# Attention stage of a fused eight-layer kernel: q and k of all heads projected beside v, and stacked by transfers

## Chip, cores and metric

One core of one Trainium2 chip runs the whole program. The metric is the device time of one execution in microseconds; the kernel before was run three times.

## The reference, cut to what matters

The program is a chain of layers on x of shape (4, 512, 256) in fp32: a mixture of experts (8 experts), a state-space layer, the same experts again, a second mixture of experts (32 experts), attention, and the second experts once more. Each has a layer norm ahead of it and is added to x. The change touches the attention only:

```python
mixed = x @ Wqkv.T                  # x: normalised rows, (512, 4, 256)
q, k, v = mixed split per head      # 16 heads of 16 columns
scores = (q * norm) @ k.T           # per batch and head, 512 x 512
probs = softmax(scores)
out = (probs @ v) @ Wproj.T + bproj
```

## The kernel before

All matrix products with fp32 accuracy are made of values split into a rounded part ("hi") and a remainder ("lo"), and three products hi x hi, hi x lo, lo x hi (`PASSES`, `product`, line 73; its matmuls show as L76).

`attention` (line 1270) has three stretches, each a `Stage` with barriers at its end. The first normalises x and writes its transpose `xT` (hi and lo). The second (name `atw`) transposes Wqkv and Wproj on TensorE (`atw_W`, `atw_Wp`), splits them on ScalarE (hi, L1372 to L1378) and VectorE (lo, L1404 to L1410), and projects v of all 16 token tiles into `v_all` (PSUM banks `atw_V`, copied by ScalarE, L1381). wq and wk are kept in a layout of 64 columns a head, blocks (0, 1, 3) of 16 filled and block 2 zero.

The third (name `atm`) is the loop. Its unit is a pair of heads of one batch: 4 batches x 8 pairs = 32 pairs, each of 8 units (2 heads x 4 tiles of 128 rows). For a pair there are four streams, shifted against each other:

- project (L1525): 6 matmuls for q and 6 for k make psQ and psK, 128 rows of 512 tokens: for each of two heads a stack of 64 rows. ScalarE rounds them to `q_hi` and `k_hi` (L1630, L1635), VectorE makes the stacks `q_stack` and `k_stack` (L1681, L1686) by subtracting the rounded part where a mask column says so. A q stack holds (hi, hi, 0, lo) and a k stack (hi, lo, 1 or 0, hi), so that one matmul with 64 rows gives all three products.
- score (S, L1538) and row maximum (L1664) on VectorE; then the negated maxima are put in columns (L1670, L1672), transposed by TensorE (L1547) and added to the q stack (`q_shifted`, L1677).
- scoreT (T, L1557), the shifted scores transposed; ScalarE forms exp twice, `probs` (L1616) and its rounded form `probs_hi` (L1617); GpSimd forms `probs_lo` (L1497).
- values (C, L1568), two matmuls with the value rows of the pair, a block of ones beside them for the sums; ScalarE reads them (L1624, L1625), VectorE inverts and normalises (L1694, L1698), ScalarE and VectorE split the context (`ctx_hi` L1640, `ctx_lo` L1702), and `output` (L76, `atm_Q`) multiplies with Wproj and adds to x (L1709).

The value rows of a batch stand in `v_batch`, which GpSimd fills for the next batch, pair by pair (`fill`, L1486 and L1488), out of `v_all`. The order on every engine is written out by hand in its `step(b, n)`: in step n TensorE does T of pair n + 1, S of pairs n + 2 and n + 3, projects pair n + 4 and makes C of pair n + 1 three units behind T. The steps -4 to 2 fill the pipeline; steps 3 to 10 are a hardware loop over the first three batches (`whole`), and are written out for the last batch, where `there` drops what belongs to a batch after it. PSUM is full: one bank for Q, one for K, two each for S, T and C. T of a unit waits until ScalarE has read T two units before, S until VectorE has reduced S two units before, and the probabilities have a ring of 4 (`RING`).

## Time and profile before

| | us |
|---|---|
| runs shown, median (lowest, highest) | 3049.7 (3047.41, 3055.34) |
| the profiled execution, its own time | 3055.75 |
| its span | 3054.0 |
| busy: PE, DVE, ACT, POOL | 2763.7, 2027.5, 1359.9, 1391.6 |
| mean granted TensorE clock | 0.939 |

The attention lies between about 2059 and 2552 us of the span. The profile names engines PE (TensorE matmul), PEld (weight load), DVE (VectorE), ACT (ScalarE), POOL (GpSimd) and SP (SyncE, which only issues transfers here). A row gives the time of an instruction; in the order of time, what stands in brackets is how long the engine was idle before it, and what ended that. PEclk is the clock that TensorE was granted, as a share of 2.4 GHz.

### The profile page before, as it was taken

The numbers are of one execution on the slowest core, as the hardware profiler recorded it, in microseconds if no ns is written. First come the engines' busy times: TensorE is split into PE (matmuls) and PEld (weight loads), VectorE is DVE, ScalarE is ACT, GpSimd is POOL, SyncE is SP. The second block draws the span as 40 slices with busy tenths as digits, with TensorE's granted clock in tenths as the row PEclk, the third lists the DMA queues.
The fourth block names the chain that finished last, engine by engine and source line by source line (L and its number), as shares of the span: only waits on it lengthen the run. The fifth ranks groups of instructions, "written<-read, shape, count | busy, mean of one in ns | idle before, by whom it ended". The sixth has DMA issues, their size and how long they took to land. (4 is left out here: it accounts for less than half of the span.)

```text
span 3054.0 us, 47284 instructions
## 1 busy us (share of the span) xinstructions
PE 2763.7 (90%) x14144; PEld 1961.3 (64%) x14144; DVE 2027.5 (66%) x3579; ACT 1359.9 (45%) x3256; POOL 1391.6 (46%) x1434
## 2 busy tenths in 40 slices
PE   5997399999999999489948999997999997899998
PEld 2664267767677777256626888885455544688887
DVE  5321689989899999522245666655788885566665
ACT  2221356656556665312222222225989894222222
POOL 1332266767677777333322131304888884122220
PEclk7999599999999999699978999998999997899999
DMA  6111300000000000421132232210000001223221
GB/s 232 42 43 48 65 14 1 14 15 1 15 14 14 1 14 1 155 78 42 41 96 64 79 93 77 77 41 14 1 1 0 1 0 40 68 78 93 77 78 63
DMA packets 143859, 144.50 MB, mean 47 GB/s; under 512 B 64765, under 2 KB 106270, under 8 KB 143590
## 3 DMA queue, kind: packets, MB, share of 16 engines
q1 hardware_dynamic: 131942, 119.17, 12.9%
q0 software_dynamic: 7488, 18.63, 2.0%
q10 hardware_dynamic: 4224, 4.19, 0.4%
q8 instruction: 100, 1.64, 0.2%
q14 instruction: 105, 0.86, 0.1%
HBM read 126.72 MB, written 17.05 MB: 47 GB/s over the span
## 5 line engine op out<-in xcount | busy, mean ns | idle before, releaser
L1497 POOL TENSOR_TENSOR atm_probs_lo<-atm_probs,atm_probs_hi 128x512 fp32r<-128x512 f32 x256 | 329.5, 1311 | 73.9 <-ACT atm_probs_hi L1617 73.5
L556 POOL TENSOR_TENSOR f_e_g_hi<-f_e_raw_g,zero 128x768 fp32r<-128x768 f32 x16 | 24.5, 1531 | 575.9 <-PE f4x_O L76 244.5
L2127 POOL TENSOR_TENSOR ssmm_mix<-ssmm_decay,ssmm_cb 128x512 f32<-128x512 f32 x128 | 189.7, 1482 | 190.5 <-DVE ssmm_decay L2388 177.4
L2365 DVE SCALAR_TENSOR_TENSOR ssmm_conv<-ssmm_padded,ssm_conv_w_x,ssmm_conv 128x512 f32<-128x512 f32 x198 | 211.2, 1067 | 48.6 <-ACT ssmm_conv L2297 46.3
L1664 DVE TENSOR_REDUCE atm_row_max<-atm_S 128x1 f32<-128x512 f32 x256 | 168.4, 678 | 15.4 <-PE atm_S L1538 15.0
L1616 ACT ACTIVATE atm_probs<-atm_T 128x512 f32<-128x512 f32 x256 | 154.1, 602 | 43.1 <-PE atm_T L1557 41.9
L1617 ACT ACTIVATE atm_probs_hi<-atm_T 128x512 fp32r<-128x512 f32 x256 | 155.0, 606 | 0.0
L2388 DVE TENSOR_TENSOR_SCAN ssmm_decay<-ssmm_ps_decay,head_delta 128x512 f32<-128x512 f32 x128 | 154.9, 1210 | 0.0
L2234 PEld LDWEIGHTS ssmm_ps_y<-ssmm_xdt,ssmm_mix 128*128 128x128 f32 x1024 | 127.3, 195 | 32.9 <-issue 32.9
L601 ACT ACTIVATE f6x_h_hi<-f6x_h 128x512 fp32r<-128x512 f32 x96 | 60.6, 632 | 191.6 <-DVE f6x_h L695 191.6
L601 ACT ACTIVATE f4x_h_hi<-f4x_h 128x512 fp32r<-128x512 f32 x96 | 60.6, 632 | 191.5 <-DVE f4x_h L695 191.5
L2234 PE MATMUL ssmm_ps_y<-ssmm_xdt,ssmm_mix 128*128 128x64 f32 x1024 | 141.7, 283 | 0.0
L699 DVE TENSOR_TENSOR f6x_h_lo<-f6x_h,f6x_h_hi 128x512 fp32r<-128x512 f32 x96 | 81.6, 850 | 79.3 <-ACT f6x_h_hi L601 79.3
L699 DVE TENSOR_TENSOR f4x_h_lo<-f4x_h,f4x_h_hi 128x512 fp32r<-128x512 f32 x96 | 81.6, 850 | 78.7 <-ACT f4x_h_hi L601 78.7
L1557 PE MATMUL atm_T<-atm_q_shifted,atm_k_stack 64*128 64x512 f32 x256 | 129.5, 506 | 3.9 <-ACT atm_probs_hi L1617 3.7
L1538 PE MATMUL atm_S<-atm_k_stack,atm_q_stack 64*128 64x512 f32 x256 | 126.2, 495 | 1.8 <-DVE atm_row_max L1664 1.1
L2131 POOL TENSOR_TENSOR ssmm_xdt_decayed<-ssmm_xdt,ssmm_decay 128x256 f32<-128x256 f32 x128 | 125.9, 984 | 0.0
L691 DVE TENSOR_TENSOR f4x_silu<-f_lanes,f4x_silu 128x512 f32<-128x512 f32 x96 | 79.8, 831 | 65.5 <-ACT f4x_silu L598 65.3
L691 DVE TENSOR_TENSOR f6x_silu<-f_lanes,f6x_silu 128x512 f32<-128x512 f32 x96 | 79.8, 831 | 64.9 <-ACT f6x_silu L598 64.7
L2139 POOL TENSOR_TENSOR ssmm_y_sum<-ssmm_y,ssmm_x_skip 128x256 f32<-128x256 f32 x128 | 97.0, 758 | 51.8 <-DVE ssmm_y L2408 32.6
L2333 ACT ACTIVATE ssmm_x_skip<-ssmm_ps_x,ssm_d_skip 128x64 f32<-128x64 f32 x512 | 119.1, 315 | 0.2 <-issue 0.2
L76 PE MATMUL f6x_O<-f_e_d_hi,f6x_h_hi 128*128 128x256 f32 x384 | 109.3, 285 | 1.6 <-DVE x L671 1.3
(664 smaller groups left out, 9013.6 us busy)
## 6 DMA issues: line engine op xcount, KB each, us to landing
f_lanes<-f_weight_rows SPq DMA_DIRECT2D x128, 192.0 KB, 2.8
f_lanes<-f_weight_rows SPq DMA_DIRECT2D x128, 128.0 KB, 2.8
f_w_g<-in_L_ffn_w_dram SPq DMA_DIRECT2D x16, 512.0 KB, 8.6
f_w_u<-in_L_ffn_w_dram SPq DMA_DIRECT2D x16, 512.0 KB, 9.1
f_w_d<-in_L_ffn_w_dram SPq DMA_DIRECT2D x16, 512.0 KB, 10.0
f_lanes<-f_weight_rows SPq DMA_DIRECT2D x128, 64.0 KB, 2.0
f_e_raw_g<-in_L_ffn_wg_dram SPq DMA_DIRECT2D x32, 192.0 KB, 3.2
f_e_raw_u<-in_L_ffn_wu_dram SPq DMA_DIRECT2D x32, 192.0 KB, 3.7
```

The costliest lines, as they stand in the source:

```text
L691: nc.vector.tensor_tensor(sg[j][0:k, :], lanes.tiles[n % lanes.RING][0:k, :], sg[j][0:k, :], ALU.mult)\
L699: nc.vector.tensor_tensor(hr[j][1][0:k, :], hf[j][0:k, :], hr[j][0][0:k, :], ALU.subtract)\
L1497: nc.gpsimd.tensor_tensor(pr[j][1][:, :], pT[j][:, :], pr[j][0][:, :], ALU.subtract)\
L1538: nc.tensor.matmul(psS[u % 2][:, :], qs[j][rows, t * P:(t + 1) * P], ks[j][rows, :], start=True, stop=True).then_inc(s_sc, 1)
L1557: nc.tensor.matmul(psT[u % 2][:, :], ks[n % 4][rows, t * P:(t + 1) * P], q2[n % 2][rows, :], start=True, stop=True).then_inc(s_st, 1)
L1616: nc.scalar.activation(pT[j][:, :], psT[u % 2][:, :], ACT.Exp, scale=HD ** -0.5)
L1617: nc.scalar.activation(pr[j][0][:, :], psT[u % 2][:, :], ACT.Exp, scale=HD ** -0.5).then_inc(s_exp, 1)
L1664: nc.vector.tensor_reduce(mx[n % 2][:, at:at + 1], psS[u % 2][:, :], AX, ALU.max).then_inc(s_mx, 1)
L2127: nc.gpsimd.tensor_tensor(mt[j][:, :, :], lt[j][:, :, :], cb[j][:, :].unsqueeze(1).to_broadcast([P, HG, P]), ALU.mult)\
L2234: last = nc.tensor.matmul(psY[:, h * PD:(h + 1) * PD], mt[j][:, h, :], xdt[j][:, h, :], start=True, stop=True)
L2365: nc.vector.scalar_tensor_tensor(acc[j][0:m, :], xr[j][0:m, t:t + L], w[:, col, t], acc[j][0:m, :], ALU.mult, ALU.add).then_inc(s_cv if k ...
L2388: nc.vector.tensor_tensor_scan(lt[j][:, :, :].rearrange("p h i -> p (h i)"), psA[:, :], delta[:, :], 0.0, ALU.mult, ALU.add).then_inc(s_sc ...
```

## The change

q and k are projected in the second stretch, for all heads of all batches: 16 tiles of [128 x 512], four a batch (q or k, times two halves of the heads), six matmuls each, four tiles ahead of the value tiles and twelve behind. ScalarE rounds each (`hi(t)`), VectorE forms the remainder (`lo(t)`), and SP writes both to internal DRAM tensors `rows` (256 x 2048 for each of q and k, hi and lo; 32 writes of 256 KB). A ring of eight tiles is kept.

In the loop the projection, `q_hi`, `k_hi`, `stack_q` and `stack_k` are gone. SP loads each stack from `rows`: 12 transfers of 16 x 512 (32 KB) a pair, 384 in all; each of the four q and four k stacks has a semaphore of its own. The rows that no transfer fills are set once, by VectorE memsets at the start of the loop stage, which TensorE waits for. The split value rows of all batches are made in the second stretch (`v_rows`, ScalarE hi, VectorE lo), so `fill` and its waits go from GpSimd. `xT` is given back after the second stretch. The batch loop is written out in full, and the waits of the projection's psQ and psK on other streams are gone.

```diff
     with Stage(nc, name) as keep:
-        v_all = keep.sb("v_all", [P, NT, HEADS, HD])
...
+        vb = keep.sb("v_rows", [P, NT, HEADS, 64], F32R)
+        rows = [[nc.dram_tensor(f"{name}_{w}_{q}", (HEADS * HD, T), F32, kind="Internal").ap() for q in ("hi", "lo")]
+                for w in "qk"]
+        s_wr = [keep.sem(f"qk_rows{b}") for b in range(B)]
+        with turned(nc, M), Stage(nc, name + "w") as s:
...
+            @block.sync
+            def _(sp):
+                for t in range(B * TILES):
+                    b, w, half = t // TILES, t % TILES // HALVES, t % HALVES
+                    sp.wait_ge(s_qlo, t + 1)
+                    for q in range(2):
+                        sp.dma_start(rows[w][q][half * P:(half + 1) * P, b * L:(b + 1) * L], tiles[t % (2 * TILES)][q][:, :].bitcast(F32))\
+                            .then_inc(s_wr[b], 16)
...
+                nc.gpsimd.memset(vb[:, :, :, 2 * HD:64].bitcast(F32), 1.0).then_inc(s_ones, 1)
+                pool.wait_ge(s_ones, 1)
...
+                def project(t):
+
+                    b, w, half = t // TILES, (wq, wk)[t % TILES // HALVES], t % HALVES
+                    for k in range(KD):
+                        last = product(nc, psV[t % 2][:, :],
+                                       [a[:, k, 8 * half:8 * half + 8, :].rearrange("p s d -> p (s d)") for a in w],
+                                       [a[:, k, b * L:(b + 1) * L] for a in xT], k == 0, k == KD - 1)
+                    last.then_inc(s_qk, 1)
+
+                for t in range(TILES):
+                    if t >= 2:
+                        pe.wait_ge(s_qlo, t - 1)
+                    project(t)
...
+                for t in range(TILES, B * TILES):
+                    if t < TILES + 2:
+                        pe.wait_ge(s_vout, NT - 1 + t - TILES)
+                    else:
+                        pe.wait_ge(s_qlo, t - 1)
+                    project(t)
...
-                    nc.scalar.activation(values(wv[0], k), columns(k, 2), ACT.Copy)
-                    for w, c in ((wq, 0), (wk, 1)):
-                        for dst in blocks(w[0], k):
-                            last = nc.scalar.activation(dst, columns(k, c), ACT.Copy)
-                    last.then_inc(s_hi, 1)
+                    nc.scalar.activation(pairs(wq[0], k), columns(k, 0), ACT.Copy)
+                    nc.scalar.activation(pairs(wk[0], k), columns(k, 1), ACT.Copy)
+                    nc.scalar.activation(pairs(wv[0], k), columns(k, 2), ACT.Copy).then_inc(s_hi, 1)
...
+                def hi(t):
+                    act.wait_ge(s_qk, t + 1)
+                    if t >= 2 * TILES:
+                        act.wait_ge(s_wr[t // TILES - 2], 2 * TILES * 16)
+                    nc.scalar.activation(tiles[t % (2 * TILES)][0][:, :], psV[t % 2][:, :], ACT.Copy).then_inc(s_qhi, 1)
...
                     act.wait_ge(s_v, t + 1)
-                    nc.scalar.activation(v_all[:, t, :, :].rearrange("p h d -> p (h d)"), psV[t % 2][:, 0:D], ACT.Copy)\
-                        .then_inc(s_vout, 1)
+                    nc.scalar.activation(vb[:, t, :, 0:HD], token_rows(t), ACT.Copy).then_inc(s_vhi, 1)
+                for t in range(TILES, B * TILES):
+                    hi(t)
...
-                dve.wait_ge(s_zero, 1)
+                def lo(t):
+                    dve.wait_ge(s_qhi, t + 1)
+                    nc.vector.tensor_tensor(tiles[t % (2 * TILES)][1][:, :], psV[t % 2][:, :], tiles[t % (2 * TILES)][0][:, :],
+                                            ALU.subtract).then_inc(s_qlo, 1)
...
+                for t in range(NT):
+                    dve.wait_ge(s_vhi, t + 1)
+                    nc.vector.tensor_tensor(vb[:, t, :, HD:2 * HD], token_rows(t), vb[:, t, :, 0:HD], ALU.subtract)\
+                        .then_inc(s_vout, 1)
+                for t in range(TILES, B * TILES):
+                    lo(t)
...
-            vb = s.sb("v_batch", [P, TB, HEADS, 64], F32R)
-            qh = s.sb("q_hi", [P, 512], F32R)
-            kh = s.sb("k_hi", [P, 512], F32R)
...
-                with eng.Fori(0, LAST) as b:
+                for b in range(B):
                     for n in ROUND:
                         step(b, n)
-                for n in ROUND:
-                    step(LAST, n)
...
+            @block.sync
+            def _(sp):
+                for g in range(B * PAIRS):
+                    b, n, j = g // PAIRS, g % PAIRS, g % 4
+                    if n == 0:
+                        sp.wait_ge(s_wr[b], 2 * TILES * 16)
+                    if g >= 4:
+                        sp.wait_ge(s_q2, g - 2)
+                        sp.wait_ge(s_st, (g - 3) * UN)
+                    for stack, landed, sources in ((qs[j], s_qs[j], (rows[0][0], rows[0][0], rows[0][1])),
+                                                   (ks[j], s_ks[j], (rows[1][0], rows[1][1], rows[1][0]))):
+                        for a, source in zip((0, 1, 3), sources):
+                            for h in range(2):
+                                at = 64 * h + HD * a
+                                sp.dma_start(stack[at:at + HD, :].bitcast(F32),
+                                             source[(2 * n + h) * HD:(2 * n + h + 1) * HD, b * L:(b + 1) * L])\
+                                    .then_inc(landed, 16)
...
-                    if b is not LAST and n in ROUND:
-
-                        fill(b + 1, n - 3, b * PAIRS + (n + 6), after=b * HEADS + (2 * n - 4))
-
-                nc.gpsimd.memset(vb[:, :, :, 32:64].bitcast(F32), 1.0)
-                for n in range(PAIRS):
-                    fill(0, n, n + 1)
...
-                def project(b, n, w, first, last):
-
...
                     if u == 0:
-                        pe.wait_ge(s_qs, b * PAIRS + (n + 2))
-                        pe.wait_ge(s_ks, b * PAIRS + (n + 2))
+                        pe.wait_ge(s_qs[j], b * (PAIRS // 4 * 96) + (n // 4 + 1) * 96)
+                        pe.wait_ge(s_ks[j], b * (PAIRS // 4 * 96) + (n // 4 + 1) * 96)
                     pe.wait_ge(s_mx, b * NU + (n * UN + u + 1))
...
-                        pe.wait_ge(s_vb, b * PAIRS + (n + 1))
-                        last = nc.tensor.matmul(psC[h][0:64, :], vb[:, t, n % PAIRS * 2 + h, :], pr[u % RING][q][:, :],
+                        last = nc.tensor.matmul(psC[h][0:64, :], vb[:, (b + n // PAIRS) * TB + t, n % PAIRS * 2 + h, :], pr[u % RING][q][:, :],
...
-                        if there(b, n + 4):
-                            pe.wait_ge(s_qs, b * PAIRS + (n + 6))
...
-                        if there(b, n + 4):
-                            if u in (2, 3):
-                                project(b, n + 4, wq, 3 * u - 6, 3 * u - 4)
-                            if u in (6, 7):
-                                project(b, n + 4, wk, 3 * u - 18, 3 * u - 16)
...
+                pe.wait_ge(s_pads, 1)
...
-                def q_hi(b, n):
...
-                def k_hi(b, n):
...
-                def stack_q(b, n):
...
-                def stack_k(b, n):
...
+                for j in range(4):
+                    for at in (32, 96):
+                        nc.vector.memset(qs[j][at:at + HD, :].bitcast(F32), 0.0)
+                        last = nc.vector.memset(ks[j][at:at + HD, :].bitcast(F32), 0.0)
+                last.then_inc(s_pad, 1)
+                dve.wait_ge(s_pad, 1)
+                for j in range(4):
+                    for at in (32, 96):
+                        last = nc.vector.memset(ks[j][at:at + 2, :].bitcast(F32), 1.0)
+                last.then_inc(s_pads, 1)
...
         with turned(nc, M):
             ffn1(nc, M, "f4", *e_in, y_rows=y_rows)
-            attention(nc, M, "at", *s_in)
+        attention(nc, M, "at", *s_in)
+        with turned(nc, M):
             ffn1(nc, M, "f6", *e_in)
```

Three places of the built program. TensorE in a step of the loop, before, from the transposes of the maxima on (`atm_T` T, `atm_S` S, `atm_C` C):

```order
L1547 MATMUL atm_K<-ident,atm_neg_max_columns 128x128 x4
L1557 MATMUL atm_T<-atm_q_shifted,atm_k_stack 128x512
L1538 MATMUL atm_S<-atm_k_stack,atm_q_stack 128x512
L1568 MATMUL atm_C<-atm_probs_hi,atm_v_batch 64x512
L1568 MATMUL atm_C<-atm_probs_lo,atm_v_batch 64x512
L1557 MATMUL atm_T<-atm_q_shifted,atm_k_stack 128x512
L1538 MATMUL atm_S<-atm_k_stack,atm_q_stack 128x512
L1525 MATMUL atm_K<-xT_hi,at_wk_hi 128x512
L1525 MATMUL atm_K<-xT_lo,at_wk_hi 128x512
L1525 MATMUL atm_K<-xT_hi,at_wk_lo 128x512
L1568 MATMUL atm_C<-atm_probs_hi,atm_v_batch 64x512
L1568 MATMUL atm_C<-atm_probs_lo,atm_v_batch 64x512
```

and now, at the same place:

```order
L1567 MATMUL atm_K<-ident,atm_neg_max_columns 128x128 x4
L1577 MATMUL atm_T<-atm_q_shifted,atm_k_stack 128x512
L1560 MATMUL atm_S<-atm_k_stack,atm_q_stack 128x512
L1586 MATMUL atm_C<-atm_probs_hi,at_v_rows 64x512
L1586 MATMUL atm_C<-atm_probs_lo,at_v_rows 64x512
L1577 MATMUL atm_T<-atm_q_shifted,atm_k_stack 128x512
```

The three projection matmuls between S and C are gone from every such unit.

SP in the loop stage, the loads of the first pair of heads, where before it had nothing:

```order
L1533 DMA atm_q_stack<-at_q_hi 16x512 x4
L1533 DMA atm_q_stack<-at_q_lo 16x512 x2
L1533 DMA atm_k_stack<-at_k_hi 16x512 x2
L1533 DMA atm_k_stack<-at_k_lo 16x512 x2
L1533 DMA atm_k_stack<-at_k_hi 16x512 x2
```

Twelve transfers now stand before the first S of every pair.

VectorE at the end of the second stretch and the start of the third, and then the last memsets of the pads with the first row maxima:

```order
L1447 TENSOR_TENSOR at_qkT_lo<-atw_V,at_qkT_hi 128x512 x4
L1454 TENSOR_TENSOR at_v_rows<-atw_V,at_v_rows 128x16x16 x16
L1447 TENSOR_TENSOR at_qkT_lo<-atw_V,at_qkT_hi 128x512 x12
L41 UNCONDITIONAL_BRANCH
L1657 UNCONDITIONAL_BRANCH
L1720 MEMSET atm_q_stack 16x512
L1721 MEMSET atm_k_stack 16x512
```

```order
L1720 MEMSET atm_q_stack 16x512
L1721 MEMSET atm_k_stack 16x512
L1726 MEMSET atm_k_stack 2x512 x8
L1662 TENSOR_REDUCE atm_row_max<-atm_S 128x1 x8
L1668 TENSOR_SCALAR atm_neg_max_columns<-atm_row_max 128x2x4
```

VectorE now has 32 remainders in the second stretch, and 16 memsets of 16 x 512 (eight times the two rows above) and 8 of 2 x 512 ahead of its first row maximum.

## Rows read from the trace of the kernel before

**Rows 1.** Busy time by stretch (us, engines, PEclk = granted clock): value projection; one batch.
```profile
2086.00:2101.00 15.00, 13.74 (x95) 13.53 (x94) 0.45 (x1) 6.17 (x16) 2.40 (x2) 0.83 0.00 1
2226.00:2330.00 104.00, 100.63 (x429) 52.73 (x427) 88.08 (x135) 92.90 (x179) 87.75 (x80) 1.00 0.00 1
```

**Rows 2.** Order of time on TensorE: start us, us, engine, line, operation.
```profile
2263.67 0.50 PE L1557 MATMUL atm_T<-atm_q_shifted,atm_k_stack 64*128 64x512 f32 x1
...
2264.71 0.50 PE L1557 MATMUL atm_T<-atm_q_shifted,atm_k_stack 64*128 64x512 f32 x1
...
2266.49 0.50 PE L1557 MATMUL atm_T<-atm_q_shifted,atm_k_stack 64*128 64x512 f32 x1
```

**Rows 3.** Groups by line, 2226 to 2330, ScalarE and GpSimd: busy, mean ns.
```profile
L1635 ACT ACTIVATE atm_k_hi<-atm_K,at_one_k 128x512 fp32r<-128x512 f32 x8 | 5.5, 693 | 0.0
L1630 ACT ACTIVATE atm_q_hi<-atm_Q 128x512 fp32r<-128x512 f32 x8 | 4.9, 617 | 0.0
L1640 ACT ACTIVATE atm_ctx_hi<-atm_ctx 128x512 fp32r<-128x512 f32 x4 | 2.5, 633 | 0.0
...
L1497 POOL TENSOR_TENSOR atm_probs_lo<-atm_probs,atm_probs_hi 128x512 fp32r<-128x512 f32 x64 | 82.5, 1314 | 14.8 <-ACT atm_probs_hi L1617 14.8
```

**Rows 4.** Order of time on ScalarE: first exponentials of pairs, and k_hi.
```profile
2123.34 0.60 ACT L1616 ACTIVATE atm_probs<-atm_T 128x512 f32<-128x512 f32 x1 [2.68 <-PE atm_T L1557]
...
2223.44 0.60 ACT L1616 ACTIVATE atm_probs<-atm_T 128x512 f32<-128x512 f32 x1 [1.25 <-PE atm_T L1557]
...
2485.91 0.60 ACT L1616 ACTIVATE atm_probs<-atm_T 128x512 f32<-128x512 f32 x1 [1.26 <-PE atm_T L1557]
...
2499.36 0.60 ACT L1616 ACTIVATE atm_probs<-atm_T 128x512 f32<-128x512 f32 x1 [1.25 <-PE atm_T L1557]
...
2500.33 0.69 ACT L1635 ACTIVATE atm_k_hi<-atm_K,at_one_k 128x512 fp32r<-128x512 f32 x1
2500.90 0.61 ACT L1616 ACTIVATE atm_probs<-atm_T 128x512 f32<-128x512 f32 x1
...
2510.77 0.60 ACT L1616 ACTIVATE atm_probs<-atm_T 128x512 f32<-128x512 f32 x1 [0.39 <-PE atm_T L1557]
```

**Rows 5.** Order of time, weight preparation and value projection.
```profile
2084.24 1.08 DVE L1407 TENSOR_TENSOR at_wk_lo<-atw_W,at_wk_hi 128x256 fp32r<-128x256 f32 x3
...
2085.37 0.29 PEld L76 LDWEIGHTS atw_V<-atw_wv_hi,xT_hi 128*128 128x128 f32 x1 [4.32 <-DVE at_wk_lo L1407]
...
2099.78 0.38 ACT L1381 ACTIVATE at_v_all<-atw_V 128x256 f32<-128x256 f32 x1 [0.33 <-PE atw_V L76]
```

**Rows 6.** Order of time, start of the loop stage.
```profile
2100.85 1.80 POOL L1503 MEMSET atm_v_batch<- 128x2048 f32 x1 [12.60 <-POOLq L44]
...
2109.53 0.46 PE L1538 MATMUL atm_S<-atm_k_stack,atm_q_stack 64*128 64x512 f32 x1 [0.72 <-issue]
...
2120.38 1.28 DVE L1664 TENSOR_REDUCE atm_row_max<-atm_S 128x1 f32<-128x512 f32 x2
...
2122.80 0.50 PE L1557 MATMUL atm_T<-atm_q_shifted,atm_k_stack 64*128 64x512 f32 x1
```

**Rows 7.** Busy time by stretch, then order on TensorE, end of the last batch.
```profile
2499.40:2510.80 11.40, 10.16 (x43) 4.55 (x43) 9.66 (x17) 10.91 (x22) 9.26 (x8) 1.00 0.00 0
2521.00:2537.00 16.00, 16.00 (x35) 6.67 (x34) 3.17 (x4) 12.34 (x23) 12.14 (x11) 0.51 0.00 0
...
2523.99 0.79 PE L1557 MATMUL atm_T<-atm_q_shifted,atm_k_stack 64*128 64x512 f32 x1
...
2525.76 0.79 PE L1557 MATMUL atm_T<-atm_q_shifted,atm_k_stack 64*128 64x512 f32 x1
```

**Rows 8.** DMA issues: count, KB each, median us to landing; one issue on SP.
```profile
out_dram<-x SPq DMA_DIRECT2D x1, 2048.0 KB, 7.5
ssm_raw_bc<-in_L_attn_W_in_dram SPq DMA_DIRECT2D x18, 32.0 KB, 2.8
...
2553.59 0.46 SPq L1245 DMA_DIRECT2D f6s_s_raw_g<-in_L_ffn_sg_dram  x1
```

More of the change, by code:

```diff
@@ L1304, in attention @@
             bias = s.sb("bias", [P, D])
-            s_w, s_p, s_b, s_zero, s_pad = (s.sem(n) for n in ("w", "p", "b", "zero", "pad"))
-            s_tw, s_tp, s_hi, s_lo, s_v, s_vout, s_mask, s_bias = (
-                s.sem(n) for n in ("tw", "tp", "hi", "lo", "v", "v_out", "mask", "bias"))
+            s_w, s_p, s_b, s_pad = (s.sem(n) for n in ("w", "p", "b", "pad"))
+            s_tw, s_tp, s_hi, s_lo, s_v, s_vhi, s_vout, s_bias, s_ones = (
+                s.sem(n) for n in ("tw", "tp", "hi", "lo", "v", "v_hi", "v_out", "bias", "ones"))
             def loads(sp):
@@ L1433, in attention @@
             psC = [s.ps(f"C{j}") for j in range(2)]
-            (s_zero, s_vb, s_q, s_k, s_qh, s_kh, s_qs, s_ks, s_sc, s_mx, s_mc, s_mt, s_q2, s_st, s_exp, s_pv, s_cu, s_rc,
+            s_qs, s_ks = ([s.sem(f"{n}_stack{j}") for j in range(4)] for n in "qk")
+            s_pad, s_pads = s.sem("pad"), s.sem("pads")
+            (s_zero, s_sc, s_mx, s_mc, s_mt, s_q2, s_st, s_exp, s_pv, s_cu, s_rc,
              s_ctx, s_chi, s_clo, s_o, s_x) = (s.sem(n) for n in (
-                 "zero", "vb", "q", "k", "qh", "kh", "qs", "ks", "score", "max", "maxcols", "maxT", "q2", "scoreT",
+                 "zero", "score", "max", "maxcols", "maxT", "q2", "scoreT",
                  "exp", "pv", "raw_ctx", "recip", "ctx", "ctx_hi", "ctx_lo", "o", "x"))
-            s_chain, s_pool_passed, s_vhi, s_plo = (s.sem(n) for n in ("chain", "pool_passed", "v_hi", "probs_lo"))
+            s_chain, s_plo = (s.sem(n) for n in ("chain", "probs_lo"))
             UN = 8
@@ L1510, in _ @@
             def _(pe):
-                def project(b, n, w, first, last):
-                    if first == 0:
-                        pe.wait_ge(s_qs if w is wq else s_ks, b * PAIRS + (n + 1))
-                        if w is wq and n - 4 in ROUND:
-                            pe.wait_ge(s_x, b * PAIRS + (n - 6))
-                        if w is wk and n >= 2:
-                            pe.wait_ge(s_q2, b * PAIRS + n)
-                    toks = bass.ds(b * L + n // PAIRS * L, L)
-                    at = n % PAIRS
-                    for p in range(first, last + 1):
-                        k, (i, j) = p // 3, PASSES[p % 3]
-                        lhs = w[i][:, k, 2 * at:2 * at + 2, :, :].rearrange("p h a d -> p (h a d)")
-                        done = nc.tensor.matmul((psQ if w is wq else psK)[:, :], lhs, xT[j][:, k, toks],
-                                                start=p == 0, stop=p == 5)
-                    if last == 5:
-                        done.then_inc(s_q if w is wq else s_k, 1)
                 def score(b, n, u):
@@ L1645, in step @@
                             exp(b, n + 1, u)
-                        if u == 0 and there(b, n + 3):
-                            k_hi(b, n + 3)
                         if u == 2 and chunk_at(b, n - 1):
                             context_hi(b, (n - 3) // 2)
-                        if u == 4 and there(b, n + 4):
-                            q_hi(b, n + 4)
                         if u in (1, LAG + 1) and there(b, n):
@@ L1716, in step @@
                             row_max(b, *score_at(n, u))
-                        if u == 0 and there(b, n + 3):
-                            stack_k(b, n + 3)
                         if u == 1 and chunk_at(b, n - 1):
@@ L1724, in step @@
                             context_lo(b, (n - 3) // 2)
-                        if u == 6 and there(b, n + 4):
-                            stack_q(b, n + 4)
                         if u == 7 and chunk_at(b, n + 1):
@@ L1737, in _ @@
                 dve.sem_inc(s_q2, 1)
-                dve.sem_inc(s_qs, 1)
-                dve.sem_inc(s_ks, 1)
                 dve.sem_inc(s_x, 1)
```

75 lines of the change are left out of this document (21 added, 54 removed).

## The prediction

> **What bounds the kernel now.** The change touches one stage of a long chain of stages, so I read first the busy time by stretch, to find what the attention stage waits for. In its batch loop [rows 1] TensorE is busy for 100.63 of 104 us, ScalarE for 92.90, VectorE for 88.08 and GpSimd for 87.75. Busy time can overstate a pipelined TensorE, so the order of time on it comes next [rows 2]: from one atm_T matmul to the next it is 1.04 us in a unit of T, S and two C matmuls, and 1.78 us in a unit that also holds three projection matmuls. TensorE goes from one matmul straight to the next; it is the bound. ScalarE has an idle gap once a pair of heads, before its first exponential, which TensorE ends: 1.25 us before 2223.44, 1.26 before 2485.91 [rows 4].
>
> The reader should keep the length of a pair: from 2223.44 to 2485.91 lie 20 pairs [rows 4], 13.12 us each. The first 8 took 100.10 us (2123.34 to 2223.44), the one from 2485.91 to 2499.36 took 13.45, and the next, from 2499.36 to 2510.77, 11.41.
>
> **Term 1, the pairs.** The change takes 12 projection matmuls a pair from TensorE (four units of 1.78 become 1.04 [rows 2]: 3.0 us), k_hi and q_hi from ScalarE (693 and 617 ns [rows 3]), both stack instructions from VectorE, and both fills from GpSimd. What TensorE alone would need is 13.1 - 3.0 = 10.1 us. So ScalarE becomes the bound, and the trace holds a preview: the pair at 2499.36 belongs to a step of the last batch that no longer projects or fills (pair n + 4 is not there). It took 11.41 us, with one k_hi left in it that held the next exponential back by 0.57 (2500.33 to 2500.90 [rows 4]). That gives 10.84. Every second pair also has a ctx_hi of 0.63 [rows 3], about 0.52 from start to start: 0.26 a pair, so 11.1. I take 11.2, because the next pair of the preview lacks most of its S matmuls. Inside that figure stands a gap of 0.39 us, before 2510.77 [rows 4], which stays: ScalarE waits for the first T of the next pair behind the output projection. Gain: the first 8 pairs 100.1 - 4 x 10.4 - 4 x 11.2 = 13.7 (the first four have no output projection, six matmuls of 256 columns, about 0.8); the next 20, 262.5 - 224 = 38.5; the one at 2485.91, 2.2; the preview pair 0.6. **Sum -55 us.** Bounds: GpSimd, which after an exponential forms probs_lo in 1.31 us, 8 times a pair [rows 3], 10.5 us at most; so with ScalarE's gap gone a pair would take 10.7, 14 us better. Above, half of the gain per pair lost to engines near their limit together (12.2): 28 us worse.
>
> **Term 2, projecting beforehand.** Now the value projection starts at 2085.37, released by the last at_wk_lo [rows 5]. The weight preparation falls from 7 to 3 instructions for each k on ScalarE and VectorE; 8 fewer of about 0.33 us on VectorE (three took 1.08 [rows 5]) and no mask instructions: 3 us earlier. Then come 16 tiles of six 512-column matmuls. At the upper clock three such matmuls cost 0.74 (1.78 - 1.04), a tile 1.48. With two PSUM banks the chain matmuls, hi (0.6), lo (0.7), next matmuls costs 2.8 with no wait in it for two tiles, less than TensorE's 2.96, so 1.48 a tile. The clock was low for the start of this stretch (granted 0.83 over 15 us [rows 1]: (1 - 0.83) x 2 x 15 = 5 us at 1.2 GHz), so the first four tiles cost 5.9 + 2.5 = 8.4. The 16 value tiles took 14.8 (2085.37 to 2100.2 [rows 5]), without the low clock 12.3 or 0.77 a tile; with a VectorE remainder in the chain I take 0.85. Stretch: 8.4 + 16 x 0.85 + 12 x 1.48 + 1.4 for the last hi and lo + 0.9 for two issues = 42.1, against 14.8 now. **Sum +24 us** (42.1 - 14.8 - 3). Writes: 8.4 MB, two of 256 KB a tile. The kernel's last one, 2048 KB, lands after 7.5 us [rows 8], 280 GB/s with the landing in it. If the writes keep the pace of the tiles (524 KB in 1.48 us, 354 GB/s) they cost nothing; at half that pace the tile ring waits 2 us and the first stack loads queue behind 7 us of writes: bound +9, taken 0. The ones of v_rows and the bias addition, on GpSimd, are hidden under the longer TensorE stretch.
>
> **Term 3, filling the pipeline.** From the first instruction of the loop stage (2100.85) to the first S (2109.53) it is 8.7 us [rows 6]. Now the first S waits for two things: 12 stack loads issued on SP, and the pads, 16 VectorE memsets of 16x512 and 8 of 2x512. An issue takes 0.46 us of SP, and 32 KB land after 2.8 [rows 8]: 12 x 0.46 + 2.8 = 8.3 us. VectorE's memsets appear nowhere in the trace. The nearest row is a pair of its 512-element reductions, 1.28 us for two, 0.6 apart [rows 6]: 24 x 0.6 = 14.4. A lower bound is 0.2 each, where the loads decide at 8.3; an upper one 0.68 each. I take 0.6: **+6 us** (-0.3 to +8). From first S to first T it was 13.3 us, with projections and stack instructions between; now 13 row maxima at 0.62, a max_columns, a shift and the transposes, some 9.3: **-4 us**. TensorE was nearly idle before, so its first units run at 1.2 GHz: **+3 us**, if the clock rises as it did at 2085.
>
> **Term 4, in the loop, costed at nothing.** SP issues 12 loads a pair, 5.5 us of its time out of 11; SP has nothing else here. The stack of pair g is free when the T matmuls of pair g - 4 are done, and S of pair g starts a whole step and three units later, about 15 us; issue and landing need 8.3. Cover 6 us a pair; only if landing took 9 us instead of 2.8 would S be late, and then VectorE's maxima, and T two steps behind. The writing-out of the batch loop: the pair at 2485.91 already stands in the batch that is written out, and it took 13.45 where the looped ones took 13.12 on the mean [rows 4], so nothing is gained. The Trainium skill, "Runtime: NRT & Kernel Launch", section "Instruction fetch mechanics", says that a taken branch breaks sequential fetching and costs a stall; no row here shows one, and I add no gain for it.
>
> **The sum** is -55 + 24 + 6 - 4 + 3 = -26 us. The profiled execution took 3055.75 us (span 3054.0), 6 above the median of 3049.7: it would become 3029.8, and the median 3023.7. **Forecast 3024 us**, chance 0.58. Its own range, from the better pair (-14) to a pair of 11.6 (+12) with slow pads and writes in part, is 3010 to 3042.
>
> **Rival A, the engines hold each other up** (0.12). A pair stays at 12.3: ring of four probabilities, two T banks, GpSimd at 10.5 and ScalarE at 10.7 of it. For it: TensorE waits in the preview pair for ScalarE. Against: that pair took 10.84 with all these waits in it. Price 29 x 1.1 = +32: 3056, no difference.
>
> **Rival B, the clock stays down at the start of the loop** (0.17). This ends slower. While S matmuls alone run, paced by VectorE, TensorE is loose, and the clock is at 1.2 GHz when the loop begins; with the projections gone, T, S, C, C follow each other with weight loads between. The trace has the case [rows 7]: from 2521 to 2537, with neither projections nor S, the granted clock is 0.51 although TensorE's rows fill 16.00 of 16.00 us, and a unit took 1.77 (2523.99 to 2525.76). Before it fell there, the engine had been loosely used; it did not rise for the whole stretch. With S (512 columns at 1.2 GHz, 0.43) a unit is 2.2, a pair 17.6 and its transposes about 1, or 8 us over the new pair without output. Four pairs, until the first output projection, make 33 less the 3 already counted: -26 + 30 = +4, 3054. A whole batch of eight makes +66 - 3: 3087. It turns the sign from the fourth pair on. Against: in the preview pair the clock stayed at 1.00 [rows 7] with the same four matmuls a unit, so once up it holds. Chance 0.07 for about four pairs, 0.10 for more. The Trainium skill, "TensorE: Matmul & The Clock Gate", section "What's actually happening", holds that an engine kept busy is released to its full clock; by that the loop would start low and rise at once, and the sum stays 3024. The stretch of rows 7 speaks against taking a full busy row for enough.
>
> **Rival C, writes and stack loads are late** (0.07): +9, 3033; still faster. **Rival D, the bound moves to GpSimd and the pads are quick** (0.06): -14 - 6, 3004. That the change doesn't do what it says: the order of the built program shows it does.
>
> **How the numbers follow.** 0.3% of the time, 9 us, is about what a measurement can tell. Faster by more: forecast 0.58 (less its upper edge, 0.01), C 0.07, D 0.06: 0.70. Within: A 0.12, B's four pairs 0.05, the edge: 0.14. Slower: the rest of B and of A: 0.16. The range 3004 to 3058 leaves out B's longer forms and half of A and D.
>
> **What the profile would show.** Right: pairs of 11.0 to 11.4 from exponential to exponential; ScalarE without k_hi and q_hi, idle 0.4 a pair; no S waiting for a DMA; the projecting stretch near 42 us; first S some 14.5 us into the stage, behind VectorE memsets. Wrong: granted clock near 0.5 in the first pairs (B); ScalarE gaps ended by TensorE that itself waits for probs_lo (A); S waiting for q_stack transfers (C).

## The result, and the profile after

| | median us (lowest, highest) |
|---|---|
| before, 7 runs | 3050.06 (3047.41, 3059.38) |
| after, 7 runs | 3038.18 (3035.58, 3041.1) |
| ratio, 95% interval | 0.9953 (0.9942, 0.9964) |

The change makes the kernel faster, by 12 to 14 us, about half of the 26 that were forecast. The profiled execution took 3038.18 us with a span of 3036.3, against 3054.0.

The loop first. Busy time by stretch (us, then PE, PEld, DVE, ACT, POOL, granted clock, DMA share, GB/s), in the changed kernel:

```profile
2300.00:2400.00 100.00, 86.12 (x378) 38.91 (x376) 86.67 (x136) 95.82 (x184) 93.26 (x72) 1.00 0.13 36
```

Beside [rows 1] TensorE has come down from 97% to 86%, and ScalarE has gone up to 96%. In the order of time on ScalarE a pair has one gap left, the 0.37 us that the prediction expected to stay; a ctx_hi stands in every second pair:

```profile
2497.87 0.60 ACT L1628 ACTIVATE atm_probs<-atm_T 128x512 f32<-128x512 f32 x1 [0.37 <-PE atm_T L1577]
...
2502.20 0.63 ACT L1642 ACTIVATE atm_ctx_hi<-atm_ctx 128x512 fp32r<-128x512 f32 x1
...
2509.43 0.60 ACT L1628 ACTIVATE atm_probs<-atm_T 128x512 f32<-128x512 f32 x1 [0.36 <-PE atm_T L1577]
```

First exponentials follow each other in 10.64, 10.34, 10.52, 10.34 us for the first four pairs and then in 11.56 and 10.86 by turns, 11.21 on the mean, to the end.

Now the place where the time was lost, the weight preparation. Order of time on VectorE, GpSimd and TensorE:

```profile
2075.99 16.24 DVE L1432 COPY atw_w_proj_twice<-atw_w_proj 128x256 f32<-128x256 f32 x4 [0.72 <-PEq L44]
2092.15 0.41 DVE L1438 TENSOR_TENSOR atw_wq_lo<-atw_W,atw_wq_hi 128x256 fp32r<-128x256 f32 x1
...
2075.95 6.93 POOL L1338 MEMSET at_v_rows<- 128x8192 f32 x1 [7.89 <-POOLq L44]
2082.96 8.92 POOL L1342 TENSOR_TENSOR x<-x,atw_bias 128x4096 f32<-128x4096 f32 x1
...
2094.27 0.80 PE L76 MATMUL atw_V<-xT_hi,atw_wq_hi 128*128 128x512 f32 x1
```

VectorE's four small copies into w_proj_twice, for which TensorE waits, last 16.24 us. They begin 0.04 us behind GpSimd's memset and end 0.35 us behind its bias addition. The view of this tile gives the single ones, first before the change and then after (minimum, median, maximum in ns):

```profile
L1397 DVE COPY atw_w_proj_twice<-atw_w_proj x4: 409/473/474, 2077.9 to 2079.0; 128x256 f32<-128x256 f32 x4
```
```profile
L1432 DVE COPY atw_w_proj_twice<-atw_w_proj x4: 273/3655/8886, 2076.0 to 2091.9; 128x256 f32<-128x256 f32 x4
```

The first of the four took 7.03 us (to the end of the memset), the second 0.27, the third 8.89 (to the end of the addition), the last 0.28. So the first projection stands at 2094.27, where 2082.4 was expected.

The pace of the projecting stretch, order of time on TensorE: the first value tile, one that waits for a remainder, and the first projection tile behind them:

```profile
2101.69 0.39 PE L76 MATMUL atw_V<-atw_wv_hi,xT_hi 128*128 128x256 f32 x1
...
2104.99 0.38 PE L76 MATMUL atw_V<-atw_wv_hi,xT_hi 128*128 128x256 f32 x1 [0.22 <-DVE at_v_rows L1454]
...
2117.27 0.40 PE L76 MATMUL atw_V<-xT_hi,atw_wq_hi 128*128 128x512 f32 x1
```

The start of the loop stage, GpSimd, VectorE and TensorE (16 memsets on VectorE before the last group; the S group's idle time names its releaser):

```profile
2138.62 0.52 POOL L1547 MEMSET atm_neg_max_columns<- 128x512 f32 x1 [46.74 <-POOLq L44]
...
2138.79 0.48 DVE L1720 MEMSET atm_q_stack<- 16x512 f32 x1 [1.85 <-PEq L44]
...
2148.16 4.88 DVE L1726 MEMSET atm_k_stack<- 2x512 f32 x8 [0.16 <-DVE atm_k_stack L1721]
...
2153.09 0.80 PE L1560 MATMUL atm_S<-atm_k_stack,atm_q_stack 64*128 64x512 f32 x2 [17.52 <-DVE atm_k_stack L1726]
...
2163.93 0.62 PE L1577 MATMUL atm_T<-atm_q_shifted,atm_k_stack 64*128 64x512 f32 x1
```

Transfers, 2090 to 2200: count, KB each, median us to landing:

```profile
at_q_hi<-at_qkT_hi SPq DMA_DIRECT2D x8, 256.0 KB, 2.3
...
atm_k_stack<-at_k_hi SPq DMA_DIRECT2D x27, 32.0 KB, 1.8
```

A ledger of the two profiled executions, each step from rows of both ([rows 4 to 6] and those above):

| step | before | after | difference | forecast |
|---|---|---|---|---|
| start of the first value tile, or projection | 2085.37 | 2094.27 | +8.9 | -3 |
| from there to the loop stage's first instruction | 15.5 | 44.4 | +28.9 | +27.3 |
| to the first S | 8.7 | 14.5 | +5.8 | +6 |
| to the first T | 13.3 | 10.8 | -2.4 | -4 + 3 |
| first exponential of pair 0 to that of pair 30 | 387.4 | 333.3 | -54.2 | -55 |
| from there to the end of the span | 543.2 | 538.4 | -4.8 | 0 |

### The profile page after: what moved, and what is told of

It reads as the page before. It is cut to its first block and busy times, and to the rows that moved or that the text cites. A ratio compares the mean times of both kernels' runs of the same rounds, so it can differ in the third digit from the quotient of the medians.

```text
span 3036.3 us, 45681 instructions
## 1 busy us (share of the span) xinstructions
PE 2688.8 (89%) x13856; PEld 1902.7 (63%) x13856; DVE 2026.6 (67%) x3558; ACT 1333.8 (44%) x3200; POOL 1374.1 (45%) x1362
## 5 line engine op out<-in xcount | busy, mean ns | idle before, releaser
L1586 PE MATMUL atm_C<-atm_probs_hi,at_v_rows 128*64 128x512 f32 x256 | 113.8, 444 | 16.5 <-ACT atm_raw_ctx L1637 11.9
L1577 PEld LDWEIGHTS atm_T<-atm_q_shifted,atm_k_stack 64*128 64x128 f32 x256 | 47.5, 185 | 127.5 <-ACT atm_probs_hi L1629 97.9
```

The source lines that it names most:

```text
L1577: nc.tensor.matmul(psT[u % 2][:, :], ks[n % 4][rows, t * P:(t + 1) * P], q2[n % 2][rows, :], start=True, stop=True).then_inc(s_st, 1)
```

## The experiments

Each ratio is to the kernel before, with its 95% interval; the change itself is 0.9953. Rows of experiments are of their own profiled executions.

**1. GpSimd's long instructions behind the copies.**
```
             def _(pool):
+                pool.wait_ge(s_pad, 1)
                 nc.gpsimd.memset(vb[:, :, :, 2 * HD:64].bitcast(F32), 1.0).then_inc(s_ones, 1)
```


> The change with one wait added: GpSimd's memset of the ones in v_rows and its bias addition start only when VectorE has finished its four copies into w_proj_twice. In the changed kernel those four copies took 16.24 us (before the change 1.60), from 2075.99, and ended with GpSimd's bias addition. Theory H (the two long GpSimd instructions hold VectorE's copies): the copies take 1.6 us again, the first projection starts at 2082 instead of 2094.27, and the time falls by 12 us against the changed kernel, to a ratio of 0.9914 with the kernel before (the change itself: 0.9953). Rival L (the copies are late for another reason, such as their data or a new order on VectorE): they take 10 us or more still, and the ratio stays within 0.002 of 0.9953. A third way, M: the copies are quick, but the projections then share VectorE and the SBUF with the running memset and bias addition (16 us) and lose half of it again: 0.9935.

Measured: 0.9909 (0.9896, 0.9922), 3024.66 us. The tile's view and the first projection:

```profile
L1433 DVE COPY atw_w_proj_twice<-atw_w_proj x4: 285/287/294, 2077.6 to 2078.2; 128x256 f32<-128x256 f32 x4
...
2082.50 0.50 PE L76 MATMUL atw_V<-xT_hi,atw_wq_hi 128*128 128x512 f32 x1 [0.65 <-DVE atw_wv_lo L1441]
```

The copies are down to 0.29 us each, and one wait, with no work taken away, returns 0.0044 of 3050, 13 us. From the first copy to the first projection it is 4.9 us instead of 18.3. The reading H holds and L falls. M falls too: the same two instructions, now beside the first projections, cost nothing that shows. The Trainium skill, "SBUF — State Buffer", section "SBUF: two separate sides", says that VectorE and GpSimd share a pair of ports as an exclusive lock, held for a whole instruction by the one that starts first, for a VectorE copy in one of its fast modes against any GpSimd instruction. The trace agrees, with 7.03 us for a copy behind a memset of 6.93.

**2. Only the bias addition behind the copies** (the wait moved to just ahead of it).

> Only GpSimd's bias addition waits for VectorE's copies; the memset of the ones (6.93 us) stays ahead and starts with them. It tells which of GpSimd's two instructions holds what. Theory H: a copy waits until the GpSimd instruction that runs at its time has ended, so one copy takes about 7 us, the other three 0.3 to 0.5 each, all four about 8.2; the first projection starts at about 2086.3 and the ratio is 0.9927. If the memset, which reads nothing, did not hold a copy, they would take 1.6 and the ratio would be 0.9914. If it were the memset alone and not the addition, nothing would change: 0.9953.

Measured: 0.9934 (0.9921, 0.9947). Copies and memset:

```profile
L1433 DVE COPY atw_w_proj_twice<-atw_w_proj x4: 274/280/7031, 2072.5 to 2079.9; 128x256 f32<-128x256 f32 x4
...
2072.47 6.93 POOL L1338 MEMSET at_v_rows<- 128x8192 f32 x1 [7.88 <-POOLq L44]
```

One copy waits for the memset, the three others are free: 7.63 us for all, where 8.2 were forecast. The interval of the ratio touches those of the change and of experiment 1, so this reading rests on the rows. Each of GpSimd's two instructions holds one copy for its own length; the one that writes alone holds no less than the one that also reads.

**3. The same work in quarters.**
```
-                nc.gpsimd.memset(vb[:, :, :, 2 * HD:64].bitcast(F32), 1.0).then_inc(s_ones, 1)
+                for i in range(4):
+                    last = nc.gpsimd.memset(vb[:, 4 * i:4 * i + 4, :, 2 * HD:64].bitcast(F32), 1.0)
+                last.then_inc(s_ones, 1)
```
and the bias addition likewise, over four tiles of tokens at a time.

> GpSimd's memset and its bias addition are each cut into four instructions over a quarter of the tile (about 1.7 and 2.2 us each), with nothing moved or made to wait. Theory H with one copy let through at each boundary between GpSimd's instructions: four copies cost about four pieces of 1.7 us, 7 us in all instead of 16.24, and the ratio is 0.9923. Rival: GpSimd's waiting instruction takes its turn first at each boundary, so the copies still end with the last piece (16 us), 0.9953.

Measured: 0.9920 (0.9907, 0.9933), 0.0033 under the change. The four copies and the four memsets:

```profile
2077.72 7.63 DVE L1436 COPY atw_w_proj_twice<-atw_w_proj 128x256 f32<-128x256 f32 x4 [0.72 <-PEq L44]
...
2077.68 7.32 POOL L1339 MEMSET at_v_rows<- 128x2048 f32 x4 [7.88 <-POOLq L44]
```

7.63 us were forecast as 7. The first copy took 3.65, so it waited over two pieces; the second and third took 1.97 each and came through at the next two boundaries, the last 0.27. From there on GpSimd's instructions follow each other in 1.89 and 2.02 us instead of 1.74. Shorter instructions are thus a remedy in part, 0.0033 of the 0.0044 of experiment 1, where the order can't be changed.

**4. The fixed rows of the stacks shared.** VectorE writes those of stack 0, GpSimd those of stacks 1 to 3, and TensorE waits for one stack at a time.
```
-                for j in range(4):
-                    for at in (32, 96):
...
-                last.then_inc(s_pads, 1)
+                pads(nc.vector, dve, [0], s_pad, s_pads)
...
+                pads(nc.gpsimd, pool, [1, 2, 3], s_padp, s_padsp)
...
+                        if b == 0 and n in (1, 2, 3):
+                            pe.wait_ge(s_padsp, n)
```


> The changed kernel with the fixed rows of the stacks split: VectorE writes those of stack 0 alone (6 memsets, each waiting for the one before), GpSimd, idle then, those of stacks 1 to 3 (18 memsets in a chain), and TensorE waits for them one stack at a time. In the changed kernel the first S came 14.5 us into the loop stage, behind 24 VectorE memsets of 0.585 us from start to start. Theory P (the memsets decide when the first S comes): it comes when the 12 stack loads have landed, 12 x 0.42 + 1.8 = 6.9 us, so 7.6 us sooner, ratio 0.9928. Rival Q: GpSimd's small memsets are slow (1 us or more each) or hold up VectorE's row maxima, and S of pairs 1 to 3 wait for them; half of it is lost, 0.994. Rival R: the loads land late and decide: no change, 0.9953.

Measured: 0.9930 (0.9917, 0.9944). VectorE's first memset and TensorE's first S:

```profile
2140.91 0.48 DVE L1485 MEMSET atm_q_stack<- 16x512 f32 x1 [1.86 <-PEq L44]
...
2147.87 0.80 PE L1573 MATMUL atm_S<-atm_k_stack,atm_q_stack 64*128 64x512 f32 x2 [10.18 <-DMA atm_k_stack<-at_k_hi]
...
2163.06 1.20 DVE L1683 SCALAR_TENSOR_TENSOR atm_neg_max_columns<-atm_row_max,atm_neg_max_columns 128x8 f32<-128x8 f32 x1
```

From VectorE's first memset to the first S it is 7.0 us instead of 14.3, and the releaser is now a transfer. So the memsets had set the first S, and the loads by themselves need 6.9, as reckoned. The last row is the same wait in small: an instruction on 8 columns with two SBUF inputs, 0.17 us elsewhere, takes 1.20 beside GpSimd's probs_lo.

**5. Two more copies a pair on ScalarE.**
```
+                        if u in (3, 6) and there(b, n + 1):
+                            nc.scalar.activation(spare[:, :], wp[0][:, 0:2, :].rearrange("p m n -> p (m n)"), ACT.Copy)
```


> The changed kernel with two more instructions on ScalarE for each pair of heads: copies of 128x512 elements into a tile that nothing reads. A pair has 11.2 us, ScalarE busy for 95.8% of it, with one idle gap of 0.37 a pair. Theory S (ScalarE sets the length of a pair): 2 x 0.48 from start to start, less at most the gap of 0.37, come on top of each of 32 pairs: +0.6 to +0.96 a pair, +19 to +31 us, a ratio of 1.0015 to 1.0055 with the kernel before. Rival G (GpSimd's probs_lo, 93.5% busy, sets it, and ScalarE waits for it): a third of that at most, under +10 us, below 0.9985.

Measured: 1.0029 (1.0013, 1.0046). Pairs take 12.07 and 11.37 by turns, 11.72 on the mean (+0.51), with some of 13.4 to 13.6 among them; ScalarE is busy for 97.75 of 100 us and GpSimd for 87. In all +23 us, inside theory S, but not by ScalarE alone: 0.51 a pair (forecast 0.6 or more) makes 16 us, and the other 7 come from five pairs of 13.4 to 13.6. In each of these a T matmul of 0.64 to 0.79 us stands at the end, at the output projection, for 0.50 elsewhere: the clock had fallen. In the pair that ends at 2299.11 TensorE idled for 1.21 us and then worked without a gap, at a granted 0.57:

```profile
2295.50:2299.50 4.00, 4.00 (x14) 2.35 (x14) 2.60 (x4) 2.70 (x6) 3.67 (x3) 0.57 0.16 44
```

That ScalarE sets the pair still follows: rival G allowed under 10 us.

**6. Four more matmuls a pair on TensorE** (every second S issued twice).

> The changed kernel with four more matmuls on TensorE for each pair: every second S matmul is issued twice in a row, into the same bank. About 0.23 us each, 0.93 a pair, 29 us in all, a third of what the change took away. Theory S (ScalarE sets the length of a pair and TensorE idles for 13% of it, 1.5 us): the pairs stay near 11.2 us, and the time rises by 0 to 6 us (in the filling of the pipeline, where TensorE's clock is low, and where the output projection delays the next T): ratio 0.9953 to 0.9973. Rival T (TensorE's order is still the bound, with idle time that can't be used): +29 us, 1.005.

Measured: 0.9989 (0.9977, 1.0001), 0.0036 above the change: 11 us, more than S allowed (6), far under T (29). The order on ScalarE at the start of a pair:

```profile
2302.34 0.60 ACT L1631 ACTIVATE atm_probs<-atm_T 128x512 f32<-128x512 f32 x1 [0.37 <-PE atm_T L1580]
2302.84 0.59 ACT L1632 ACTIVATE atm_probs_hi<-atm_T 128x512 fp32r<-128x512 f32 x1
2303.62 0.60 ACT L1631 ACTIVATE atm_probs<-atm_T 128x512 f32<-128x512 f32 x1 [0.19 <-PE atm_T L1580]
```

A second gap of 0.19 has come in behind the first, and pairs take 11.79 and 11.10 (+0.23 on the mean, 7 us over 31); the filling and pair 0 (11.85) at the low clock take most of the rest. Of the 0.93 us added to a pair a quarter comes through: TensorE's slack is real, but the rows above suggest that it can't be used next to the output projection, where T is already late.

**7 and 8. Stack loads half a pair and a whole pair later.**
```
-                        sp.wait_ge(s_st, (g - 3) * UN)
+                        sp.wait_ge(s_st, (g - 3) * UN + 4)
```
and `(g - 2) * UN`.

> The changed kernel with SP waiting half a pair longer (four more T matmuls, 5.6 us) before it issues a pair's 12 stack loads. The prediction gave the loads 6 us of cover; from the traces now, S of pair g starts about 15 us after the loads may be issued and they need 12 x 0.42 + 1.8 = 6.9, so the cover is 8 us. Both say: 5.6 us later costs nothing, ratio 0.9953 (within 0.0015). Rival: the loads already land just in time, since their landing grows beside 35 GB/s of other traffic, and S waits: +2 us or more a pair, 1.01 or more.

> The same with SP waiting a whole pair longer (eight more T matmuls, 11.2 us), beyond the cover of 6 or 8 us. S of the pair then waits for its stacks: 11.2 - 8 = 3.2 us late by the traces now (5.2 by the cover that the prediction gave), and TensorE, which takes its work in order, holds the T matmuls behind it. ScalarE has two T banks ahead, about 2 us: so 2 to 4 us a pair for 28 pairs, +55 to +110 us, a ratio of 1.013 to 1.031. Rival (a cover far longer than thought): no change, 0.9953.

Measured: 0.9960 (0.9946, 0.9974) and 1.0212 (1.0188, 1.0235). The first changes nothing, the second costs 79 us. In the second, TensorE in order of time, then its stretch:

```profile
2312.82 0.47 PE L1560 MATMUL atm_S<-atm_k_stack,atm_q_stack 64*128 64x512 f32 x1 [2.18 <-issue]
...
2315.89 0.79 PE L1577 MATMUL atm_T<-atm_q_shifted,atm_k_stack 64*128 64x512 f32 x1
...
2245.00:2340.00 95.00, 79.74 (x295) 36.18 (x295) 70.47 (x106) 78.12 (x146) 73.61 (x57) 0.87 0.12 29
```

TensorE idles 2.2 us before S (the profile names no releaser; "issue" stands there), and after it the clock falls for some matmuls (0.79 for a T of 0.50; granted 0.87). Most pairs take 13.5. So the cover is over 5.6 and under 11.2 us, and it hides the loads entirely as the change has them.

**9. The kernel before with its batch loop written out.**
```
-                with eng.Fori(0, LAST) as b:
+                for b in range(B):
                     for n in ROUND:
                         step(b, n)
-                for n in ROUND:
-                    step(LAST, n)
```


> The kernel before, with only its batch loop written out (four batches in a row instead of a hardware loop over three and a fourth written out); same instructions, same waits. The prediction gave this part nothing. Theory N: a ratio of 1.000, within 0.002. Rival I: the branch or the registers of the loop cost something, a few us each of three times round: 0.997 to 0.998. Rival J: longer code is fetched anew and costs more than it saves: above 1.002.

Measured: 0.9996 (0.9988, 1.0005). Nothing, as the prediction priced it.

**10 and 11. Both mends together; and TensorE kept busy before the first S.**
```
+                for i in range(26):
+                    nc.tensor.matmul(psC[i % 2][:, :], vb[:, 0, 0:2, :].rearrange("p h c -> p (h c)"), tiles[0][0][:, :],
+                                     start=True, stop=True)
                 pe.wait_ge(s_pads, 1)
```


> The change with both mends together: GpSimd's memset and bias addition behind VectorE's copies (alone 0.9909), and the fixed rows of the stacks shared between VectorE and GpSimd (alone 0.9930). The change itself measured 0.9953. They touch two places that follow each other on the path, so they should add: 0.9953 - 0.0044 - 0.0023 = 0.9886, some 3019 us. If the second were hidden by the first (the bias addition now ends later, and GpSimd comes late to the memsets), it would stay at 0.9909.

> The same with 26 matmuls of 512 columns on TensorE between the stages, while the first stack loads are under way (their results are overwritten by the first C matmuls). The prediction took +3 us for TensorE's low clock at the start of the loop; in the changed kernel the granted clock was 0.50 from the first S to about 2171, 18 us, S took 0.79 instead of 0.49. Theory W: with the engine busy until shortly before the first S, the clock is still 1.00 there, S to T takes 9.3 us instead of 10.8, and 2 us are gained on the previous kernel: 0.9880. Rival: with S alone in flight, paced by VectorE's maxima at 0.6 to 0.7 us, the clock falls again, or the extra matmuls run at the low clock and hold up the first S: 0 to +3 us, 0.9886 to 0.9896.

Measured: 0.9886 (0.9872, 0.9899), 3018.65 us, and 0.9885 (0.9871, 0.9898), 3015.77. The mends add, as forecast (0.9886), within the interval. Of the added matmuls, in the second kernel:

```profile
2128.11 7.50 PE L1634 MATMUL atm_C<-at_qkT_hi,at_v_rows 128*128 128x512 f32 x26 [3.24 <-PEq L44]
2135.54 0.49 PE L1574 MATMUL atm_S<-atm_k_stack,atm_q_stack 64*128 64x512 f32 x2
...
2134.00:2140.00 6.00, 4.55 (x16) 2.13 (x14) 3.93 (x7) 0.00 (x0) 4.44 (x9) 1.00 0.25 70
2140.00:2146.00 6.00, 5.32 (x13) 2.65 (x13) 5.30 (x10) 0.15 (x1) 0.00 (x0) 0.60 0.25 71
2146.00:2152.00 6.00, 5.79 (x15) 2.56 (x15) 5.46 (x8) 4.97 (x10) 4.98 (x5) 0.50 0.19 60
```

The clock is 1.00 at the first S and is lost again while S alone is in flight. First S to first exponential falls from 11.45 to 10.3 us, the filler ends 0.4 later than the loads would, and no difference can be measured.

**12. ctx_hi on VectorE.**
```
-                    nc.scalar.activation(cr[m % 2][0][:, :], cx[m % 2][:, :], ACT.Copy).then_inc(s_chi, 1)
+                    nc.vector.tensor_copy(cr[m % 2][0][:, :], cx[m % 2][:, :]).then_inc(s_chi, 1)
```


> The changed kernel with ctx_hi, one copy of 128x512 elements from SBUF to SBUF in every second pair, moved from ScalarE to VectorE. Theory S alone (ScalarE sets the pair): every second pair falls from 11.56 to about 11.0, 15 times 0.5 = 8 us less, 0.9927. Theory H beside it (GpSimd and VectorE hold each other's SBUF instructions): GpSimd runs probs_lo for 93% of the time, so the copy is held until the running one ends (up to 1.3 us) and holds GpSimd's next in turn for 0.3 to 0.6; probs_lo then comes later, and C and the ring of four with it. GpSimd has 0.7 us of idle time a pair to give, so some of the gain is left: 0.993 to 0.9955, and the copy is seen in the trace at 0.8 us or more on the mean, against 0.29 for a copy of 256 elements that was held by nothing.

Measured: 1.0015 (1.0005, 1.0025), 19 us slower than the change; both expectations, which had it no slower, missed. Groups on VectorE from 2200 to 2500 (busy, mean ns), in this kernel:

```profile
L1688 DVE TENSOR_TENSOR atm_ctx_lo<-atm_ctx,atm_ctx_hi 128x512 fp32r<-128x512 f32 x13 | 23.4, 1802 | 0.0
L1679 DVE TENSOR_TENSOR atm_ctx<-atm_raw_ctx,atm_recip 128x512 f32<-128x512 f32 x13 | 20.8, 1599 | 0.0
...
L1684 DVE CAST atm_ctx_hi<-atm_ctx 128x512 fp32r<-128x512 f32 x13 | 12.0, 925 | 0.0
```

and in the changed kernel:

```profile
L1686 DVE TENSOR_TENSOR atm_ctx<-atm_raw_ctx,atm_recip 128x512 f32<-128x512 f32 x14 | 22.4, 1598 | 0.0
...
L1690 DVE TENSOR_TENSOR atm_ctx_lo<-atm_ctx,atm_ctx_hi 128x512 fp32r<-128x512 f32 x13 | 9.1, 698 | 0.0
```

The copy itself is held for as long as forecast (0.93 on the mean). What was left out is the instruction behind it: ctx_lo takes 1.80 instead of 0.70. The same instruction in the two kernels, first in this one, then in the changed one with GpSimd's next probs_lo:

```profile
2307.25 1.80 DVE L1688 TENSOR_TENSOR atm_ctx_lo<-atm_ctx,atm_ctx_hi 128x512 fp32r<-128x512 f32 x1
```
```profile
2301.92 0.68 DVE L1690 TENSOR_TENSOR atm_ctx_lo<-atm_ctx,atm_ctx_hi 128x512 fp32r<-128x512 f32 x1
2302.13 1.62 POOL L1545 TENSOR_TENSOR atm_probs_lo<-atm_probs,atm_probs_hi 128x512 fp32r<-128x512 f32 x1 [0.17 <-ACT atm_probs_hi L1629]
```

In the changed kernel ctx_lo starts as one probs_lo ends (2301.96), in the 0.17 us that GpSimd waits for ScalarE, whose exponentials ctx_hi has just delayed; it is not held, and holds the next probs_lo instead, 1.62 us for 1.32. Without ctx_hi on ScalarE the next probs_lo stands there at once, and ctx_lo waits until it has ended. So 2.0 us are put on VectorE in every second pair to save 0.5 on ScalarE. VectorE, busy for 91.74 of 100 us, runs from 2301.07 to 2321.08 without a gap, ScalarE waits 1.90 us for the next pair's first T, and 11.56 turns into 12.55. Four pairs took 13.7 to 14.1, again with a T of 0.75 to 0.79 us at their end, some 5 of the 19 us.

## Why the prediction was half right

**Term 1, the pairs: right.** 11.2 us were taken and 11.21 measured, the first four 10.46 for 10.4, in all -54 for -55. That ScalarE is the new bound is shown by experiment 5, where its added work comes through but for the gap, and by experiment 6, where only a quarter of TensorE's does. Rivals A and D fall by the length of the pair.

**Term 2, projecting beforehand: the failed step.** Its stretch came out near the forecast, in part by luck: from the first projection to the end of the last remainder 42.7 us, and 1.7 more until the next stage begins, 44.4 for a forecast of 42.1 and the 0.7 that lay between the stages before. Inside it the first four tiles took 7.4 us for 8.4, the value tiles 15.6 for 13.6, since TensorE waits for a remainder at every second tile, and the other twelve 18.3 for 17.8. The writes cost nothing (2.3 us to landing), and no S in the loop waited for a load (experiment 7), so rival C did not come.

What failed is the start of it, "3 us earlier", and the sentence that hid the cost: the ones of v_rows and the bias addition "are hidden under the longer TensorE stretch". They lie under it in time, but only from 2094 on; before that they stand beside VectorE's copies, and it is VectorE that they hold up, and through it TensorE. The first projection came 8.9 us later instead of 3 earlier, 11.9 us off; experiment 1 gets 13 back by moving nothing but their start, and arrives at 0.9909, where the forecast was 3024 of 3050, 0.9915. The step asked whether GpSimd had time, not what its instructions stand beside.

In the kernel before the same addition also ran in this stage, but it started at 2079.33 when the copies, from 2077.91 to 2079.5, were as good as done; the change removed 1.0 us of small VectorE instructions ahead of the copies and put a memset of 6.93 us in the place of eight short ones. The trace of before held a hint of the price: in its loop the multiplication into ctx took 1.62 to 1.74 us and the subtraction into ctx_lo, of the same shape, 0.68.

```profile
L1698 DVE TENSOR_TENSOR atm_ctx<-atm_raw_ctx,atm_recip x12: 1620/1705/1737, 2200.2 to 2488.9; 128x512 f32<-128x512 f32 x12
...
L1702 DVE TENSOR_TENSOR atm_ctx_lo<-atm_ctx,atm_ctx_hi x12: 680/682/683, 2204.9 to 2493.6; 128x512 fp32r<-128x512 f32 x12
```

**Term 3, the filling: right in size.** First S 14.5 us into the stage (14.4 forecast), VectorE's memsets 0.60 us from start to start on the mean (0.6). Three VectorE memsets do stand in the trace of before, where the prediction says none, but of 1 to 16 elements a partition, 0.06 to 0.07 us; they would not have given the size. First S to first T took 10.8 for 9.3, the low clock in it; by this estimate the 3 us for the clock were too many by some 1.5.

**Term 4, the loads and the written-out loop, at nothing: right** (experiments 7, 8 and 9). The cover is nearer 8 us than 6, as landing took 1.8 and not 2.8.

**Rival B, the clock stays down: it turned up, and went.** The granted clock was 0.50 from the first S to about 2171, 18 us, and 1.00 from 2175 on. This covers the filling and the first pair (10.64 for 10.34), not four. Experiments 5 and 12 show it again in single pairs of a fuller loop; in the changed kernel it stayed at 1.00 there.

**The last row of the ledger, -4.8, was not forecast.** 3.7 of it lie before the last T: there the clock was 0.50 in the kernel before and 1.00 in the changed one, and in experiment 1 it was 0.50 again. It differs between executions; that it belongs to the change is not shown. The profiled execution of before was also 6 us above its median, so the ledger's -18 goes with -12 to -14 in the runs.

**The range.** 3038 lies within 3010 to 3042, but the upper edge was made of a longer pair, slow pads and late writes. None of these came; the 12 us that did come had no term, and that they fit inside the range is luck.

## What to carry to other kernels

When an instruction on GpSimd is called hidden, list what VectorE does in the same microseconds: its SBUF copies and its operations on two SBUF inputs may wait until it ends, and whoever waits for them waits too. The order is the mend (short VectorE work first, then the long GpSimd instruction, beside TensorE); cutting the long one is a second best. And read two rows of one shape whose times differ: the difference may be a wait that the trace does not print. A TensorE that is made to wait can also lose its clock: the loop of experiment 5 lost some 7 us in pairs where it had.
